# A four-layer graph network on one core: loads and stores of 125 rows made as two transfers, of rows 0 to 111 and 112 to 124

**Trace summary.** One profiled execution on the slowest core, in us unless ns is written; L12 is line 12 of the kernel. 1 busy time (PEld: TensorE's weight loads), 2 busy tenths in 40 slices (PEclk: granted clock), 3 DMA queues, 4 the chain that ended last, 5 costly groups with the idle time before them and its releaser, 6 DMA issues. The chain is left out here.

```text
span 4815.1 us, 83930 instructions
## 1 busy us (share of the span) xinstructions
PE 4297.3 (89%) x14285; PEld 2481.0 (52%) x14286; DVE 3252.8 (68%) x9216; ACT 1537.6 (32%) x5801; POOL 3113.9 (65%) x3148
## 2 busy tenths in 40 slices
PE   4998999939999988889978889798888999889997
PEld 2665655516555422223553334333336888768775
DVE  7676999958888567775345555655544666468886
ACT  4432322222232100000220000100016777667775
POOL 2886777727777367773037776677745777457775
PEclk9999999969999999999975565655569999999998
DMA  3101333323333267773023333333323333267775
GB/s 97 14 2 16 102 103 102 103 66 103 103 103 103 82 183 209 210 210 109 0 78 105 105 105 96 99 105 105 105 72 115 104 105 104 78 171 203 205 205 173
DMA packets 204723, 536.56 MB, mean 111 GB/s; under 512 B 57249, under 2 KB 78812, under 8 KB 204533
## 3 DMA queue, kind: packets, MB, share of 16 engines
q0 software_dynamic: 173600, 493.12, 36.3%
q1 hardware_dynamic: 28238, 41.30, 2.7%
q10 hardware_dynamic: 2820, 1.43, 0.1%
HBM read 502.01 MB, written 33.39 MB: 111 GB/s over the span
## 5 line engine op out<-in xcount | busy, mean ns | idle before, releaser
L902 POOL DMA_INDIRECT G<-table,stage x2080 | 1999.7, 961 | 1103.7 <-issue 631.5
L969 PE MATMUL bank<-G,sel 128*125 128x256 f32 (+2 forms) x4160 | 1916.4, 554 | 219.6 <-DMA G<-table,stage 117.4
L969 PEld LDWEIGHTS bank<-G,sel 128*125 128x125 f32 x4160 | 790.2, 230 | 1452.9 <-DVE sel L916 596.6
L1003 DVE TENSOR_TENSOR acc<-bank,acc 125x258 f32 (+2 forms) x1248 | 638.6, 512 | 425.7 <-PE bank L969 383.3
L1224 PE MATMUL bank<-G,acc 125*128 125x416 f32 x1600 | 701.4, 519 | 86.8 <-ACT acc L1260 84.3
L874 ACT ACTIVATE stage<-src_idx 128x4 int32 (+1 forms) x416 | 82.6, 201 | 1503.8 <-PE bank L969 1464.3
L902 POOL DMA_INDIRECT G<-table_src,stage x416 | 408.5, 982 | 198.6 <-issue 101.5
L1260 ACT ACTIVATE acc<-acc,G 125x128 f32<-125x128 f32 x800 | 281.3, 391 | 723.2 <-DVE acc L1234 710.3
L902 POOL DMA_INDIRECT G<-table_pt,stage x416 | 402.3, 967 | 127.8 <-issue 113.6
L596 POOL DMA_INDIRECT records_s<-acc x225 | 301.4, 1340 | 149.9 <-issue 149.9
L1538 DVE SCALAR_TENSOR_TENSOR G<-bank,wa_b 128x258 f32<-128x258 f32 x624 | 263.9, 423 | 195.3 <-PE bank L1522 190.9
(11 more groups left out here) (283 smaller groups left out, 5578.6 us busy)
## 6 DMA issues: line engine op xcount, KB each, us to landing
G<-table,stage POOLq DMA_INDIRECT x2080, 2.8
G<-table_pt,stage POOLq DMA_INDIRECT x416, 2.8
G<-table_src,stage POOLq DMA_INDIRECT x416, 3.8
table<-acc SPq DMA_DIRECT2D x25, 250.0 KB
table<-acc SPq DMA_DIRECT2D x50, 125.0 KB
records_s<-acc POOLq DMA_INDIRECT x225, 2.7
table<-acc SPq DMA_DIRECT2D x5, 629.9 KB
table_pt<-hbuf SPq DMA_DIRECT2D x25, 126.0 KB
```

The lines of the kernel that those rows point to most:

```text
L902: pool.indirect_dma_start(gathered(width, r), None, table, bass.IndirectOffsetOnAxis(ap=stage[:, r:r + 1], axis=0))\
L969: nc.tensor.matmul(bank[r % NPS][0:P, 0:width], sel[:, r % NSEL, :], gathered(width, r), start=True, stop=True).then_inc(summed, 1)
L1003: nc.vector.tensor_tensor(row, summed_in, row, ALU.add).then_inc(added, 1)
```

**Timings so far.**

| | before |
|---|---|
| time, median of 3 (lowest to highest) | 4824.32 us (4817.85 to 4824.64) |
| the profiled execution: its own time, its span | 4816.87 us, 4815.1 us |
| TensorE busy | 4297.3 us (89% of the span) |
| VectorE, ScalarE, GpSimd busy | 3252.8, 1537.6, 3113.9 us (68%, 32%, 65%) |
| DMA moved | 536.56 MB in 204,723 packets |
| of it gathers and scatters (software queue q0) | 493.12 MB in 173,600 packets |
| of it all transfers of the sync engine (q1) | 41.30 MB in 28,238 packets |
| mean granted TensorE clock | 0.874 of full speed |

**Computes.**

```python
h = jnp.maximum(_layernorm(x), 0.0)
x = x + _L0_gnn_ref(h, src, dst, edge_weight, ...)   # segment_sum(w * (h @ W)[src], dst) + b
h = jnp.maximum(_layernorm(x), 0.0)
x = x + _L1_gnn_ref(h, edge_index, ...)              # two convolutions, 512 wide, gelu, layer norms, a skip path
h = jnp.maximum(_layernorm(x), 0.0)
x = x + _L2_gnn_ref(h, edge_index, edge_weight, ...) # two weighted convolutions, leaky relu between
h = jnp.maximum(_layernorm(x), 0.0)
x = x + _L3_gnn_ref(h, src, dst, ...)                # attention: softmax over the edges of a source, weighted sum
return x
```

**Modification.** SIDES cuts the 125 rows into rows 0 to 111 and rows 112 to 124. Each load and store of 125 rows is issued as two transfers, one for each side, one after the other on the same queue. The semaphores count two arrivals for each. Loads of 128 rows (the weights, the records) and the gathers stay as they were.

```diff
@@ -55,6 +55,7 @@
 EPS = 1e-5
 ROUND = 12582912.0
 LOW = -float(2 ** 100)
+SIDES = ((0, P // 16 * 16), (P // 16 * 16, P))
 
 
 def wait_if(eng, sem, value):
@@ -227,8 +228,22 @@
 
             return table.rearrange("(p t) f -> p t f", t=TILES)
 
-        def node_rows(table, t, lo, hi):
-            return at(by_tile(table), t, lo, hi)
+        def tile_rows(buf, t, lo, hi, side):
+
+            a, b = SIDES[side]
+            if isinstance(t, int):
+                return buf[a:b, t, lo:hi]
+            return buf[a:b, bass.ds(t, 1), lo:hi].rearrange("p a f -> p (a f)")
+
+        def store_tile(sp, table, buf, t, w, stored):
+
+            for side in range(2):
+                sp.dma_start(tile_rows(by_tile(table), t, 0, w, side), tile_rows(buf, t, 0, w, side)).then_inc(stored, 16)
+
+        def store_tiles(sp, rows, buf, lo, hi_, stored):
+
+            for a, b in SIDES:
+                sp.dma_start(rows[a:b, lo:hi_, :], buf[a:b, lo:hi_, :]).then_inc(stored, 16)
 
 
 
@@ -545,8 +560,8 @@
                         table, buf, w = store
                         for t in range(0, TILES, 5):
                             sp.wait_ge(applied, t + 5)
-                            sp.dma_start(by_tile(table)[:, t:t + 5, 0:w], buf[0:P, t:t + 5, 0:w]).then_inc(stored, 16)
-                        sp.wait_ge(stored, 16 * (TILES // 5))
+                            store_tiles(sp, by_tile(table)[:, :, 0:w], buf[:, :, 0:w], t, t + 5, stored)
+                        sp.wait_ge(stored, 32 * (TILES // 5))
 
 
 
@@ -604,7 +619,7 @@
 
                 for k, value in enumerate((0.0, -1.0, 0.0, 0.0)):
                     nc.vector.memset(rec_pad[:, :, k], value).then_inc(pad_ready, 1)
-                dve.wait_ge(loaded_e, 48)
+                dve.wait_ge(loaded_e, 96)
                 dve.wait_ge(const_ready, 5)
                 nc.vector.tensor_copy(rec_in_s[:, :, 0], dst_i).then_inc(rec_built, 1)
                 nc.vector.tensor_copy(rec_in_s[:, :, 2], wgt).then_inc(rec_built, 1)
@@ -775,7 +790,7 @@
 
                 act.wait_ge(const_ready, 5)
                 nc.scalar.activation(ssq[:, 0:1], ones[0:P, 0:1], ACT.Copy)
-                act.wait_ge(loaded_x, 16)
+                act.wait_ge(loaded_x, 32)
                 with act.Fori(0, TILES) as t:
                     nc.scalar.activation(at(hbuf, t, 0, D), at(x, t, 0, D), ACT.Copy, scale=-1.0 / D, accum_out=col(mean, t))\
                         .then_inc(ln0_summed, 1)
@@ -835,18 +850,18 @@
 
             @block.sync
             def _(sp):
-                sp.dma_start(dst_i, dst_in.rearrange("(p c) -> p c", p=P)).then_inc(loaded_e, 16)
-                sp.dma_start(src_i, src_in.rearrange("(p c) -> p c", p=P)).then_inc(loaded_e, 16)
-                sp.dma_start(wgt, ew_in.rearrange("(p c) -> p c", p=P)).then_inc(loaded_e, 16)
-                sp.dma_start(x[0:P, :, :], by_tile(x_in)).then_inc(loaded_x, 16)
+                for tile, nodes in ((dst_i, dst_in), (src_i, src_in), (wgt, ew_in)):
+                    for a, b in SIDES:
+                        sp.dma_start(tile[a:b, :], nodes.rearrange("(p c) -> p c", p=P)[a:b, :]).then_inc(loaded_e, 16)
+                store_tiles(sp, x, by_tile(x_in), 0, TILES, loaded_x)
                 for tile, w, k in weights:
                     sp.dma_start(tile[:, :, :], w.rearrange("(k p) n -> p k n", k=k)).then_inc(loaded_w, 16)
                 sp.wait_ge(pad_ready, REC)
                 sp.dma_start(records_s.rearrange("(p c) k -> p c k", p=SLOTS), rec_pad).then_inc(pad_stored, 16)
                 with sp.Fori(0, TILES) as t:
                     sp.wait_ge(h0_done, t + 1)
-                    sp.dma_start(node_rows(table0, t, 0, D), at(hbuf, t, 0, D)).then_inc(h0_stored, 16)
-                sp.wait_ge(h0_stored, 16 * TILES)
+                    store_tile(sp, table0, hbuf, t, D, h0_stored)
+                sp.wait_ge(h0_stored, 32 * TILES)
                 sp.wait_ge(source_scattered, 1)
                 sp.dma_start(rec_s, records_s.rearrange("(p c) k -> p c k", p=SLOTS)).then_inc(rec_s_loaded, 16)
                 sp.wait_ge(rec_s_loaded, 16)
@@ -1194,9 +1209,8 @@
                             else:
                                 sp.wait_ge(finished, t + (base + 1))
                             table, buf, w_ = store
-                            dest = node_rows(table, t, 0, w_)
-                            sp.dma_start(dest, at(buf, t, 0, w_)).then_inc(stored, 16)
-                        sp.wait_ge(stored, 16 * TILES)
+                            store_tile(sp, table, buf, t, w_, stored)
+                        sp.wait_ge(stored, 32 * TILES)
 
         def add_to_x(t, o):
             return nc.vector.tensor_tensor(at(x, t, 0, D), o, at(x, t, 0, D), ALU.add)
@@ -1450,8 +1464,8 @@
             def _(sp):
                 with sp.Fori(0, TILES) as t:
                     sp.wait_ge(mid_done, t + 1)
-                    sp.dma_start(node_rows(table4, t, 0, D), at(acc, t, 0, D)).then_inc(mid_stored, 16)
-                sp.wait_ge(mid_stored, 16 * TILES)
+                    store_tile(sp, table4, acc, t, D, mid_stored)
+                sp.wait_ge(mid_stored, 32 * TILES)
 
         own_added = sem("own_added")
 
@@ -1569,9 +1583,8 @@
         with nc.Block() as block:
             @block.sync
             def _(sp):
-                sp.dma_start(by_tile(table_src)[:, :, 0:WPT], acc[0:P, :, 0:WPT])\
-                    .then_inc(ps_stored, 16)
-                sp.wait_ge(ps_stored, 16)
+                store_tiles(sp, by_tile(table_src)[:, :, 0:WPT], acc[:, :, 0:WPT], 0, TILES, ps_stored)
+                sp.wait_ge(ps_stored, 32)
 
             @block.gpsimd
             def _(pool):
@@ -1846,13 +1859,13 @@
             @block.sync
             def _(sp):
                 for t in range(0, TILES, 10):
-                    sp.dma_start(out_rows[:, t:t + 5, :], x[0:P, t:t + 5, :]).then_inc(out_stored, 16)
-                sp.wait_ge(out_stored, 16 * 5)
+                    store_tiles(sp, out_rows, x, t, t + 5, out_stored)
+                sp.wait_ge(out_stored, 32 * 5)
 
             @block.scalar
             def _(act):
                 for t in range(5, TILES, 10):
-                    act.dma_start(out_rows[:, t:t + 5, :], x[0:P, t:t + 5, :]).then_inc(out_stored, 16)
+                    store_tiles(act, out_rows, x, t, t + 5, out_stored)
 
 
 _INS = ["x", "src", "dst", "edge_weight", "L0_gnn_weight", "L0_gnn_bias", "L1_gnn_gamma1", "L1_gnn_beta1",
```

**After the run.** The edit saved 0.8% of the run time.

| | before | after |
|---|---|---|
| time, median (lowest to highest) of 4 runs | 4821.68 us (4817.85 to 4824.64) | 4782.47 us (4781.91 to 4786.65) |
| ratio, 95% interval | | 0.992 (0.9905 to 0.9936) |
| span of the profiled execution | 4815.1 us | 4780.7 us |
| packets of the sync engine's queue q1 | 28,238 | 32,150 |

The account below looks back on a forecast made before the run. Where the change acts, the core was taken to wait for plain transfers that do not reach all DMA engines. Savings of 17 + 19 + 3 + 1 = 40 us gave 4824 - 40 = 4784 us; predicted 4783, between 4766 and 4804.

Parts of the forecast that it names:

- The rule of divisors: Plain transfers: dealt to as many engines as divide their rows, so at most 8 rows an engine instead of 25.
- The rival: Plain transfers: the 13 rows use one engine, 20 rows in all, about 4820 us; chance within 0.2% was 0.09.
- The layer norm's store: End of the storing layer norm: the tail of 22.5 us shrinks to about 3.5, 19 us saved.
- The output: Output store in the last block: 26.1 us becomes about 9, 17 us saved, all on the path.
- The first block: VectorE's 4.99 us idle for the edge lists: about 3 us go; an earlier x may add a little.
- Tables stored tile by tile: Five stages' end waits: perhaps 0.5 us gained each, mostly taken back by a second issue of about 0.34; 1 us saved.
- The passes stay as they are: The long passes between the other stages: no change in time claimed.

**Why the prediction was right.**

The main cause of the measured 39 us is that a plain load or store of 125 rows runs on only 5 of the 16 DMA engines, 25 rows each, and the two pieces of 112 and 13 rows run on 16 and 13, at most 8 rows each. The packets show it: a transfer ends in 5 packets of 4 bytes before and in 16 + 13 after; while the output moved, 5 packets were in flight at once before and up to about 16 after, and the output's DMA share went from 0.29 to 0.73. The decisive run cut the 125 rows at 115 instead: as many transfers, but on 5 and 10 engines, 24 rows on the busiest. It took 4824.23 us, against 4818.58 of the kernel before beside it, and from the last gather to the end it took 38.4 us, where the kernel before took 37.8 and the change 24.6. So it is not that two transfers go out in place of one.

The Trainium skill states this rule in "DMA: Bandwidth & Descriptors", section "Why a DMA increments its semaphore by 16 and not by 1": the largest number up to 16 that divides the slowest dimension of size above 1 on both sides. The traces here agree for 125, 112, 13, 115 and 10 rows, by the packet counts.

Point by point:

- *The rule of divisors, read from a share of 0.29 near 5/16.* Right, as above. The rival, 13 rows on one engine for about 4820 us, did not come true: the two pieces add 24 completion packets, 13 engines among them.
- *The layer norm's store: 19 us saved.* Right: the gap between the passes fell from 76.5 to 57.3 us, 19.2, and the sync queue's wait from 22.5 to 2.9. In the trace before, one engine alone was still at work in the last 4.6 us of that wait, so up to this much of the saving was a late engine and not 25 rows in place of 8; with the cut at row 115 the late engine was missing and the gap was 71.8 us.
- *The output: 17 us saved.* Too much: 13.2, from 37.8 to 24.6 us behind the last gather. The step that failed is that time falls with the rows of the busiest engine. With 16 engines at once each was slower: the same bytes took 11.0 us an engine in place of 8.1, by share and length of the stretch. With the layer norm's and the output's stores alone cut, the kernel took 4790.40 us, 28 us below the 4818.58 us of the kernel before: most of the gain is there.
- *The first block: 3 us, from the edge lists, and a little from x.* Wrong term, mis-sized: 10.8 us, all of it from x. VectorE did start 3.4 us earlier (5.50 for 8.88 us), and GpSimd's scatter with it, but the block ends behind VectorE's last work, which waits for TensorE, and that end moved with ScalarE's start: ScalarE's first work with x came at 23.89 us in place of 38.09. With the load of x put back to one transfer it came at 35.91 us, the kernel took 4792.40 us, and the first gather came at 471.1 us, as before. Until then ScalarE was taken up by its own small loads, one issue of which took 26.88 us before, 25.92 with x whole and 8.57 after. The last packet of x ended 1.3 to 2.6 us ahead of ScalarE's first work on it, so whether x itself or these issues hold ScalarE was not separated; a shorter load of x freed both.
- *Tables stored tile by tile: 1 us saved.* Wrong sign: three stages gained 1.5, 1.0 and 1.7 us, but the middle stage lost 5.1 and the stages around l2a 2.0. With the tile stores whole again those three took 1.4, 1.1 and 0.5 us more, the middle stage took 43.7 us again, and the kernel 4777.49 us; of the 2.0 us around l2a only 1.2 lie behind the last tile, where a late store shows. The second issue was set against one wait; where tiles come every 1.08 us the sync engine's 50 issues became the limit of the whole middle stage, and 14 of them were left when ScalarE began its last tile.
- *The passes stay as they are.* Nearly: in the trace they are 5.9 us longer in all. Of it 2.3 us are in the pass on whose first microseconds the 3 MB store of a table falls. It takes 528.0 and 528.2 us in the two kernels where this store is whole, and 530.1 to 531.2 in the three where it is cut into 112 and 13 rows. A cut store ran on all engines beside the gathers. That it slows them is argued, from one profile of each. The other 3.6 us over six passes are not explained.

The sum by the traces is -10.8 - 19.2 - 13.2 for the gains, -4.2 + 7.1 for the stages with tile stores, + 5.9 for the passes: -34.4 us, the difference of the two spans. The forecast of 40 us rests on the right cause, but that it meets the 39.2 us of the medians so closely is luck. By the traces the missed gain in the first block (8 us) makes up for little more than half of the losses at the output, the tile stores and the passes (4, 4 and 6), and 5.6 us are missing. The medians hide this, since the four runs of the kernel before spread from 4817.85 to 4824.64 us; against the median of 13 further runs of it, 4818.58 us, the change saves 36.1.

**What to carry to other kernels.**

When a wait for a plain transfer lies bare, look at the mean DMA share in that stretch before anything else: 0.29 with nothing else running said that 5 of 16 engines worked, and a cut into a multiple of 16 rows and a remainder brought the stretch from the last gather to the end from 37.8 to 24.6 us. Count the issues with the wait: the wait by itself fell from 26.1 to 4.1 us, but the issues ahead of it grew from 1.2 to 10.0. Cut only transfers that something waits for (here the load of x, one layer norm's store and the output); where tiles are stored in a loop, count the issues against the time of a tile, since the second issue made one stage 5 us longer. Of a block with several inputs, ask which engine ends it before giving a price to an earlier load.

**What the runs showed of the hardware.**

- An engine's own rate falls when all work together: the output's 3,125 KB moved at 114 GB/s with a share of 0.29 over 28 us, which is 114 / (0.29 x 16) = 24.6 GB/s for each busy engine, and at 213 GB/s with 0.73, 18.2 GB/s each. The packet records agree: a packet of 5,120 bytes took 210 ns in the mean before and 279 after. The median stayed at 196 ns, so it is a part of the packets that became much slower.
- Issue of a transfer on the sync engine took 269 ns for 125 and for 115 rows (5 engines), 292 ns for 10 rows (10 engines), and 323 ns both for 112 and for 13 rows (16 and 13 engines), as medians in the loops over tiles.
- An issue can last far longer than that when much has been issued before it: the output's six issues of the sync engine took 9.98 us in all after the change, the longest 3.9 us. In the first block one small load's issue by ScalarE took 26.88 us while x came in on 5 engines, and 8.57 us while it came in on 16. No run tested why. The output's issues, ns min/median/max:

```profile
L246 SPq DMA_DIRECT2D out_x<-x x6: 332/1343/3907, 4766.3 to 4773.8; - x6
```
